# Eight split tiles a step, ScalarE's layer 2 relus two units later, and four placements of the layer 2 sums

## The edit

In the full steps tiles 3 and 9 become split and tile 8 becomes plain, so eight of sixteen are split. ACT's layer 2 relus stand at offset 8. Each step's layer 2 sums get columns of their own in `rs`, so that four placements replace nine (steps 0 and 1, the steps up to the half, the rest but the last, the last), and two waits go. `r2` and `wt1b` share the space of other tensors.

```diff
--- before.py
+++ after.py
@@ -45,8 +45,8 @@
 L0_FIRST = ((0, 1, PLAIN), (1, 1, PLAIN), (3, 1, PLAIN), (4, 1, PLAIN), (FOLD, 1, PLAIN))
 L1_SHORT = ((0, 1, PLAIN), (1, 1, PLAIN), (2, 2, PLAIN), (4, 2, CUT), (6, 2, PLAIN), (14, 2, CUT),
             (12, 2, PLAIN), (8, 2, PLAIN), (10, 2, PLAIN))
-L1_UNITS = ((0, 1, PLAIN), (1, 1, CUT), (2, 1, PLAIN), (3, 1, PLAIN),
-            (8, 1, CUT), (9, 1, PLAIN), (10, 2, PLAIN),
+L1_UNITS = ((0, 1, PLAIN), (1, 1, CUT), (2, 1, PLAIN), (3, 1, CUT),
+            (8, 1, PLAIN), (9, 1, CUT), (10, 2, PLAIN),
             (4, 1, CUT), (5, 1, CUT), (6, 1, PLAIN), (7, 1, CUT),
             (12, 2, PLAIN), (14, 1, CUT), (15, 1, CUT))
 UNIT = [max(n for units in (L0_UNITS, L1_UNITS) for _, n, k in units if k == kind) for kind in (PLAIN, CUT)]
@@ -142,12 +142,13 @@
     BY_ACT = 3
 
     LOW_AFTER = 1
-    ACT_Z0, ACT_Z1, ACT_R, ACT_SUM = 3, 3, 6, 6
+    ACT_Z0, ACT_Z1, ACT_R, ACT_SUM = 3, 3, 8, 6
     CHUNKS = [rows // J for rows in R]
     PE_G, PE_S = 2, 3
     DVE_V, DVE_R = 5, 11
     END_OF_SEQ = len(SEQ) + max(DVE_R, ACT_R) + 1
     EARLY = next(s for s in range(STEPS) if FIRST[s] >= batch // 2)
+    SHORT_STEPS = R.index(ROWS)
     HALVES = (slice(0, FIRST[EARLY]), slice(FIRST[EARLY], batch))
 
     scratch = nc.dram_tensor("fields_scratch", (2, 3 * F, W), f32, kind="Internal").ap()
@@ -178,8 +179,7 @@
         direct = sb("direct", [P, 2, W])
         z1h = sb("z1h", [P, HW])
         v2 = sb("v2", [P, QW])
-        r2 = sb("r2", [P, QW])
-        rs = sb("rs", [P, G_ROWS])
+        rs = sb("rs", [P, GATHERS])
         zs = sb("zs", [P, batch])
         zsx = sb("zsx", [64, batch])
         w0_b = sb("w0_b", [P, N0 - 1, O])
@@ -193,9 +193,10 @@
         wf_low = sb("wf_low", [P, O])
         wf_part = sb("wf_part", [P, 2, O])
         w_fold = sb("w_fold", [P, 2, O], f32r)
+        r2 = wf[:, :, :].rearrange("p a o -> p (a o)")
         w2q_sb = sb("w2q_sb", [P, 2, P])
         wt1a = sb("wt1a", [P, T1])
-        wt1b = sb("wt1b", [64, T1])
+        wt1b = w0_b[0:64, :, :].rearrange("p t o -> p (t o)")
         wt2 = sb("wt2", [P, M1, T2])
         const_sb = sb("const_sb", [P, N_CONST])
         bias_sb = sb("bias_sb", [P, N_BIAS])
@@ -534,17 +535,15 @@
 
             def finish_layer2(s):
                 act.wait_ge(s_done, s + 1)
-                if s:
-                    act.wait_ge(zsx_ready, s)
+                at = FIRST[s] // J
                 for g in range(GROUPS[s]):
                     last = nc.scalar.activation(r2[32:32 + J, g * D:(g + 1) * D], S[0:J, g * D:(g + 1) * D], ACT.Relu,
-                                                bias=bias_sb[0:J, B_2:B_2 + 1], accum_out=rs[32:32 + J, g:g + 1])
+                                                bias=bias_sb[0:J, B_2:B_2 + 1], accum_out=rs[32:32 + J, at + g:at + g + 1])
                 last.then_inc(rs_ready, 1)
 
 
             def finish_last_layer2():
                 act.wait_ge(s_done, STEPS)
-                act.wait_ge(zsx_ready, STEPS - 1)
                 nc.scalar.activation(r2[32:32 + J, 0:WIDE[-1] // J], S[0:J, 0:WIDE[-1] // J], ACT.Relu,
                                      bias=bias_sb[0:J, B_2:B_2 + 1]).then_inc(r_ready, 1)
 
@@ -726,18 +725,21 @@
                                         AX.X, ALU.add).then_inc(last_summed, 1)
 
 
-            def place_layer2(s):
-                group, n = slice(32, 32 + J), GROUPS[s]
-                dve.wait_ge(rs_ready, s + 1)
+            def place_layer2(first, end):
+
+                group, n, steps = slice(32, 32 + J), GROUPS[first], end - first
+                to = slice(FIRST[first], FIRST[first] + steps * R[first])
+                of = slice(FIRST[first] // J, FIRST[first] // J + steps * n)
+                dve.wait_ge(rs_ready, end)
                 nc.vector.tensor_tensor(
-                    zsx[group, FIRST[s]:FIRST[s] + R[s]].rearrange("p (j g) -> p j g", j=J),
-                    rs[group, 0:n].unsqueeze(1).to_broadcast([J, J, n]),
-                    const_sb[group, C_MASK:C_MASK + ROWS].rearrange("p (j g) -> p j g", j=J)[:, :, 0:n], ALU.mult)\
-                    .then_inc(zsx_ready, 1)
+                    zsx[group, to].rearrange("p (s j g) -> p s j g", s=steps, j=J),
+                    rs[group, of].rearrange("p (s g) -> p s g", s=steps).unsqueeze(2).to_broadcast([J, steps, J, n]),
+                    const_sb[group, C_MASK:C_MASK + ROWS].rearrange("p (j g) -> p j g", j=J)[:, :, 0:n]
+                    .unsqueeze(1).to_broadcast([J, steps, J, n]), ALU.mult).then_inc(zsx_ready, 1)
 
             def sum_last_layer2():
                 dve.wait_ge(r_ready, 1)
-                nc.vector.tensor_reduce(rs[32:32 + J, 0:GROUPS[-1]],
+                nc.vector.tensor_reduce(rs[32:32 + J, GATHERS - GROUPS[-1]:GATHERS],
                                         r2[32:32 + J, 0:WIDE[-1] // J].rearrange("p (b d) -> p b d", d=D),
                                         AX.X, ALU.add).then_inc(rs_ready, 1)
 
@@ -764,14 +766,17 @@
                 for s in range(STEPS - 1):
                     if q == END[1][s] + DVE_V:
                         layer2_products(s)
-                    if q == END[1][s] + DVE_R:
-                        place_layer2(s)
+                if q == END[1][EARLY - 1] + DVE_R:
+                    place_layer2(0, SHORT_STEPS)
+                    place_layer2(SHORT_STEPS, EARLY)
+                if q == END[1][STEPS - 2] + DVE_R:
+                    place_layer2(EARLY, STEPS - 1)
             last_z1h()
             last_direct()
             layer2_products(STEPS - 1)
             last_sums()
             sum_last_layer2()
-            place_layer2(STEPS - 1)
+            place_layer2(STEPS - 1, STEPS)
             for m in range(1, M1, 2):
                 top1_relu(m)
             top2_relu(1)
@@ -893,7 +898,7 @@
                 pe.wait_ge(top_in, NTOP)
                 top1(0, range(M1), 0)
                 pe.wait_ge(dense_in, 16)
-                pe.wait_ge(zsx_ready, EARLY)
+                pe.wait_ge(zsx_ready, 2)
                 top1(1, range(M1 // 2), 0)
                 layer2_weights(s)
                 top1(1, range(M1 // 2, M1), 0)
@@ -903,7 +908,7 @@
                 pe.wait_ge(summed, sum(CHUNKS[:s]))
                 pe.wait_ge(last_summed, 1)
                 top1(0, range(M1), 1)
-                pe.wait_ge(zsx_ready, STEPS)
+                pe.wait_ge(zsx_ready, 4)
                 top1(1, range(M1), 1)
                 top2(1, 0)
                 pe.wait_ge(h2_early, 1)
```

## What the kernel has to compute

```python
e = jnp.stack([tbl_0[ids[:, 0]], ..., tbl_31[ids[:, 31]]], axis=1)      # (2048, 32, 32)
def _cin(x, Ws, bs):
    h = x
    directs = []
    for i, (W, b) in enumerate(zip(Ws, bs)):                             # O = 128, 128, 1
        O, H = W.shape[0], h.shape[1]                                    # H = 32, 64, 64
        z = jnp.einsum('bhd,bmd,ohm->bod', h, x, W.reshape(O, H, F))
        z = jax.nn.relu(z + b[None, :, None])
        if i < n_layers - 1:
            h, direct = (z[:, :O // 2, :], z[:, O // 2:, :])
        else:
            direct = z
        directs.append(direct)
    return jnp.sum(jnp.concatenate(directs, axis=1), axis=-1)            # (2048, 129)
h = jnp.concatenate([z, dense_ctx], axis=1)                              # (2048, 145)
h = jnp.maximum(h @ W_top1 + b_top1, 0.0)
h = jnp.maximum(h @ W_top2 + b_top2, 0.0)
y = h @ W_top3
```

## Baseline

| what | us |
|---|---|
| time, median of 3 runs (lowest to highest) | 320.86 (319.54 to 324.01) |
| the profiled execution's own time, and its span | 321.7, 319.9 |
| cores, span | 314.0 to 319.9 |
| busy: PE, DVE, ACT, POOL | 299.4, 271.5, 202.0, 93.9 |
| PE's waits for DVE's low parts, three of them | 5.5 |
| DVE's waits for G, seven of them | 6.8 |
| DVE's waits for high parts, eight of them | 4.5 |
| first full step: raw of tile 4 starts on DVE, after an idle 3.90 | 85.56 |
| last step: raw of tiles 4 and 5 start, low of tile 4 starts after a wait of 1.06 for its high part, low of tile 5 starts | 288.45, 291.87, 294.15 |
| last step: PE starts the low pass of tile 7 after a wait of 0.47 for it, and ends layer 1 | 300.22, 307.20 |

### Profiler output for the unedited kernel

How to read it: one execution, slowest core, us unless ns; L and a number is a source line. 1 busy time by engine, 2 the same in 40 slices (tenths; PEclk the granted TensorE clock), 3 DMA queues, 4 the chain that set the end, 5 groups by cost and what they waited for, 6 DMA issues and landing times.

```text
span 319.9 us, 3410 instructions; the slowest of 8 cores (314.0 to 319.9 us)
## 1 busy us (share of the span) xinstructions
PE 299.4 (94%) x940; PEld 165.4 (52%) x940; DVE 271.5 (85%) x252; ACT 202.0 (63%) x711; POOL 93.9 (29%) x81
## 2 busy tenths in 40 slices
PE   0998599997989999999999999999999999999997
PEld 0543244543445655565555555564556545655576
DVE  2459568957599999998999899989999899988961
ACT  4146146679336587847965796768784778479632
POOL 3772028880002870185007800481010000000000
PEclk9999899999999999999999999999999999999999
DMA  6496939279559943991578339661958000910000
GB/s 126 54 253 140 272 112 294 67 169 280 221 170 309 309 116 106 357 294 47 144 290 238 106 89 348 175 174 55 302 187 234 2 1 15 263 49 0 3 0 0
DMA packets 17221, 50.98 MB, mean 159 GB/s; under 512 B 3041, under 2 KB 8690, under 8 KB 13490
## 3 DMA queue, kind: packets, MB, share of 16 engines
q1 hardware_dynamic: 13474, 45.63, 45.7%
q0 software_dynamic: 3008, 4.20, 7.3%
q10 hardware_dynamic: 720, 0.93, 1.4%
HBM read 44.53 MB, written 3.08 MB: 149 GB/s over the span
## 4 chain that ended last, share of the span: by engine, by line
PE 70%; DMA 10%; DVE 7%; issue 6%; ACT 3%; POOL 2%; SPq 1%; DVEq 0%; ACTq 0%
PE Z_even L827 25%; PE Z_odd L827 24%; PE Z L827 14%; DVE plain L683 4%; DMA xh<-fields_scratch 4%; DMA gath<-table,rows_sb 3%; DVE low L692 2%; POOL gath L441 2%; PE G L842 2%; DMA xs<-fields_scratch 1%; PE Z_even L870 1%; PE S L851 1%; ACT r L540 1%; DMA ids_sb<-ids 1%; DMA fields_scratch<-gath 1%
## 5 line engine op out<-in xcount | busy, mean ns | idle before, releaser
L479 ACT ACTIVATE high<-raw 128x1024 fp32r<-128x1024 f32 (+2 forms) x61 | 60.2, 995 | 67.7 <-DVE raw L683 67.4
L441 POOL DMA_INDIRECT gath<-table,rows_sb x64 | 86.7, 1355 | 37.2 <-ACT hs L488 19.6
L827 PE MATMUL Z_even<-plain,w_sb 128*128 128x512 f32 x168 | 77.0, 595 | 0.6 <-DVE plain L683 0.6
L692 DVE TENSOR_TENSOR low<-raw,high 128x1024 fp32r<-128x1024 f32 x53 | 64.7, 1221 | 4.5 <-ACT high L479 4.5
L683 DVE TENSOR_TENSOR plain<-xs,hs 128x1024 f32<-128x1024 f32 (+2 forms) x45 | 59.9, 1336 | 6.3 <-ACT hs L488 5.3
L827 PE MATMUL Z<-plain,w_sb 128*128 128x512 f32 x128 | 59.7, 605 | 1.3 <-DVE plain L683 1.3
L827 PE MATMUL Z_odd<-plain,w_sb 128*128 128x512 f32 x132 | 60.5, 594 | 0.0
L683 DVE TENSOR_TENSOR raw<-xh,hs 128x1024 f32<-128x1024 f32 x39 | 46.9, 1218 | 4.1 <-issue 3.9
L827 PEld LDWEIGHTS Z_even<-plain,w_sb 128*128 128x128 f32 x168 | 31.3, 189 | 32.8 <-issue 30.0
L529 ACT ACTIVATE direct<-direct 128x32 f32<-128x32 f32 x224 | 47.7, 214 | 0.2
L425 POOL DMA_DIRECT2D hs<-hs x12 | 6.4, 542 | 137.3 <-ACT hs L488 137.3
(11 more groups left out here) (87 smaller groups left out, 270.4 us busy)
## 6 DMA issues: line engine op xcount, KB each, us to landing
xs<-fields_scratch SPq DMA_DIRECT2D x14, 1024.0 KB, 9.8
xh<-fields_scratch SPq DMA_DIRECT2D x14, 1024.0 KB, 8.5
y<-fields_scratch SPq DMA_DIRECT2D x7, 512.0 KB, 6.1
xf<-fields_scratch SPq DMA_DIRECT2D x7, 512.0 KB, 9.4
fields_scratch<-gath SPq DMA_DIRECT2D x21, 128.0 KB, 1.9
hs<-hs POOLq DMA_DIRECT2D x6, 384.0 KB, 6.4
xh<-fields_scratch SPq DMA_DIRECT2D x4, 512.0 KB, 10.4
gath<-table,rows_sb POOLq DMA_INDIRECT x64, 4.6
```

Of the source, the lines that this page charges most:

```text
L441: nc.gpsimd.indirect_dma_start(gath[:, slot, g * D:(g + 1) * D], None, table, bass.IndirectOffsetOnAxis(rows_sb[:, at:at + 1], 0)).then_in ...
L479: nc.scalar.activation(to, src, ACT.Copy).then_inc(high_done, 1)
L692: nc.vector.tensor_tensor(low[:, place, 0:w], raw[:, of, 0:w], high[:, place, 0:w].bitcast(f32), ALU.subtract).then_inc(low_done, 1)
L827: last = nc.tensor.matmul(Z[:, cols], weights, features[:, cols], start=(at + k == 0), stop=end and k == len(passes) - 1)
```

## Forecast, written ahead of the run

VectorE, stalled by ScalarE's relus, was to replace TensorE as the bound at 34.87 us a cycle; 5.1 us late at the last step's tile 4 plus 2.4 at tile 5, about 7.3 reaching the end, gave 328 us, range 321.5 to 330.5.

## Measured

The kernel now needs 2.8% more time.

The kernel after takes 330.22 us (median of 4 runs, 328.99 to 333.35) where the kernel before takes 320.69 us: ratio 1.0282, 95% interval 1.0229 to 1.0335. It is slower by 9.5 us. The profiled execution took 330.17 us, its cores 323.3 to 328.4 us, mean granted clock 0.979 to 0.995.

A forecast was written before the change was run, and what follows sets the result against it.

The forecast's parts named there:

- A split tile saves TensorE 0.32 us a step: Full steps: a plain tile costs TensorE 1.72 us, a split one about 1.40, so one more split gives 33.8 us a step.
- VectorE's own work grows by 0.9 us and would still fit: Full steps: one more low part costs 1.13 us, a dropped placement returns about 0.24; work goes from about 32.75 to 33.64 us.
- The relus stall VectorE by 1.23 us at the folded tile in each of five steps: From tile 4's product, ScalarE's chain with relus takes about 8.6 us; VectorE reaches the folded low part after 7.37 us.
- The sum had 0.87 us for the four sums ahead of the relus: ScalarE's chain from tile 4's product to the folded high part, about 8.6 us, counted 0.87 us for that chunk of sums.
- a late VectorE doesn't shrink the stall: At the folded tile: both engines' stretches hang on tile 4's product, so running late does not shrink the 1.2 us stall.
- The cycle becomes 34.87 us: Full steps: VectorE's 33.64 us of work plus the 1.23 us stall set the cycle, in place of TensorE.
- In the last step the relus hold back tile 5: Last step: tile 5's low part starts 8.15 us after tile 4's product instead of 5.7, another 2.4 us.
- the last step's tile 4 only 5.1 us late: From 85.56 us, six cycles and five stalls put the last step's tile 4 at 293.6 us instead of 288.45.
- The forecast carried 7.3 us to the end: End of kernel: TensorE already waited on this chain at 300.22, so about 7.3 us of lateness reach the end: 328 us.

## Afterwards

### Why the prediction was right, and where its terms were off

**The main cause.** The kernel became slower (330.2 against 320.7 us, +2.8%) because ScalarE's order puts eight small relus, 4.05 us, between two high parts that VectorE needs, while an eighth split tile has used up the time that VectorE had to spare. With the eight relus made as one activation of 0.47 us (which leaves out the sums of the single groups), and all else as after, the kernel took 320.1 us beside 321.2 for the one before, ratio 0.993 (0.990 to 0.996). No other part of the change does it: with the placements, the dropped waits and the shared space alone it took 320.3 us (ratio 0.998, 0.995 to 1.002).

**A split tile saves TensorE 0.32 us a step.** Right in direction, and a little small. In the kernel with one relu activation a plain and a split tile still take 3.11 us together, and TensorE, busy throughout, needed 33.7 us a step instead of 34.13, so the saving is 0.4.

**VectorE's own work grows by 0.9 us and would still fit.** Right. It went from 32.64 us busy in a step to 33.52, and fitted once the relus were short, though with only 0.2 us to spare beside TensorE's 33.7.

**The relus stall VectorE by 1.23 us at the folded tile in each of five steps.** Right in mechanism; the trace has 1.38. The sum had 0.87 us for the four sums ahead of the relus, and up to the first relu they take 0.97; the other 0.05 are hundredths in the remaining terms. The claim that a late VectorE doesn't shrink the stall held too: it is 1.38 us in all five steps. That it takes both halves of the change is shown from two sides. With the relus at offset 8 and the old seven tiles the stall was 1.39 us and the step still 34.12 us, and the kernel took 323.7 us (ratio 1.008). With eight tiles and the relus back at offset 6 the stall moved to tile 4, 1.29 us, and the kernel took 329.1 us.

**The cycle becomes 34.87 us.** 34.90 measured, but that close by two errors that cancel: the stall is 0.15 us longer and VectorE's own work 0.12 us shorter than forecast (33.52 against 33.64). One step was 35.40, since it holds two of the four placements at once; that 0.5 us had not been counted.

**In the last step the relus hold back tile 5.** Right: its low part starts 8.33 us after tile 4's product (forecast 8.15, before 5.70), after a wait of 3.62 us. With the relus of that step alone made short the wait was 0.28 us and the stretch 3.3 us shorter in the trace.

**The sum was 2 us short: 328 forecast, 330.2 measured, just inside the upper bound of 330.5.** The mis-sized step is the one that has the last step's tile 4 only 5.1 us late, by six cycles from the first full step's. In the slowest core of the kernel after these six took 210.4 us (83.05 to 293.46), not 208.0: the stalls were 0.15 us longer each, the doubled placement added 0.5, VectorE waited 1.90 us once for the turned half of the hidden rows to land by DMA, and its own work was 0.12 us a step less than reckoned. That tile 4 still came 5.0 us late and tile 5's low part at 301.79 us, where the forecast had 301.7, is luck: the first full step's tile 4 had started 2.5 us sooner on that core than on the slowest core before. By the medians of the eight cores the first full step's tile 4 started 1.3 us later than before, and the last step's 5.8 us later.

What made the 2 us: the forecast started from the median before, 320.9, and the profiled execution before, whose rows it used, took 0.8 us more (321.7). The forecast carried 7.3 us to the end where its own terms give 7.5. And from tile 5's low part to the end the slowest core took 26.6 us, where the kernel before took 25.75. This last part goes with TensorE's clock: on that core the granted clock was 0.69 from 301.79 to 311.94 us, after TensorE had stood idle for 2.58 us waiting for tile 5's high part, and the chain that ended last stays on TensorE from there to the end of layer 1 (13.9 us). On the other seven cores it was 0.83 to 0.86 over the same part of the work and the tail took 25.7 us as before, so there the lower clock cost nothing.

**What a repair by order alone gives.** Moving two chunks of sums away from the relus, nothing left out, removed the stall at the folded tile but took only 3.4 us off (326.8 us), since it opened one of 0.73 us at tile 14. ScalarE is busy for 25 of 35 us a step and still makes the cycle longer: what counts is how much stands in its order before each high part.

### What to carry to other kernels

Before giving an engine more work, or moving work in its order, because it is only 60% busy, walk its order from each hand-over to the next: from the producer's instruction, add up everything that stands before the consumer's operand and compare with the time in which the consumer gets there. If both hang on the same product, running late gives nothing back, and the stall returns every cycle. A small saving on the engine that sets the pace (0.4 of 34.13 us here) is worth taking only if the next engine's spare time (1.4 us) covers both its new work (0.9) and its new waits (1.4).

### What the runs showed of the hardware that was not expected

The size of the relus' time. A relu of 4x32 from PSUM with a sum takes 0.505 us of ScalarE (eight in 4.05 us), while a copy of 128x32 in SBUF with a sum takes 0.21 us (four in 0.86 us), though it has 32 times the partitions:

```profile
191.45 0.28 ACT L540 ACTIVATE wf<-S,bias_sb 4x32 f32<-4x32 f32 x1
191.74 0.20 ACT L540 ACTIVATION_READ_ACCUMULATOR wf<-S,bias_sb 4x1 f32 x1
191.95 0.28 ACT L540 ACTIVATE wf<-S,bias_sb 4x32 f32<-4x32 f32 x1
...
195.50 0.23 ACT L530 ACTIVATE direct<-direct 128x32 f32<-128x32 f32 x1
195.63 0.19 ACT L530 ACTIVATION_READ_ACCUMULATOR direct<-direct 128x1 f32 x1
195.72 0.21 ACT L530 ACTIVATE direct<-direct 128x32 f32<-128x32 f32 x1
```

In the relus each instruction starts only after the record of the one before has ended (191.45 + 0.28, 191.74 + 0.20); in the copies it starts well inside it (195.50, 195.63, 195.72). Which property of the relus does it (PSUM as the source, the bias, the four partitions, the relu itself, or that the output lies on other partitions than the input) no run here tells apart.

The same relu over 4x256 took 0.47 us, only 0.19 more than over 4x32 for 224 more elements, so nearly all of a small one is a fixed cost of about 0.25 us. The Trainium skill's page "Perfetto Trace Analysis", section "Optimizing Scalar/DVE Operations", states an overhead for each instruction of ScalarE, about 51 ns on PSUM with a profiled latency of about twice that, and that larger operations help when the engine is saturated. The trace agrees on the direction, 4.05 us in eight against 0.67 in one; its fixed cost of about 0.25 us is larger than the page's figure. Here the grouping mattered although ScalarE was busy only 64% of the time.

**A stop of TensorE in the last step, and its clock behind it.** The last step's stall also left TensorE without work:

```profile
PE Z_even L832 <- ACT high L480: 2.8, 2, 2.6
```

TensorE stood idle for 2.5 to 2.6 us there on each of the eight cores, and over the next 10 us, up to the low part of tile 15, its granted clock was 0.69 to 0.86 on all of them: it ran for a part of that time at the lower of its two levels, 1.2 instead of 2.4 GHz. In the kernel before, the longest such wait in the last step was 0.5 us and the clock 1.00 on all cores. With the relus at offset 6 or the old tiles the waits there were at most 1.5 us each and the clock was 1.00 on every core; with the two chunks of sums moved they were up to 1.8 us and one core of eight had 0.84. These are single executions of each kernel and no run varied the wait alone, so that the wait is what lowered the clock is not shown, only that the two go together. On the slowest core the tail was 0.9 us longer than before.
